# The dense feed-forward part run in step with the sliding-window attention, with a new layout of the PSUM banks

**Profiler page.** One profiled execution on the slowest core, in us unless ns is written; L12 is line 12 of the kernel. 1 busy time (PEld: TensorE's weight loads), 2 busy tenths in 40 slices (PEclk: granted clock), 3 DMA queues, 4 the chain that ended last, 5 costly groups with the idle time before them and its releaser, 6 DMA issues.

```text
span 805.3 us, 16804 instructions
## 1 busy us (share of the span) xinstructions
PE 648.0 (80%) x5346; PEld 448.6 (56%) x5346; DVE 532.9 (66%) x1480; ACT 469.0 (58%) x1248; POOL 417.6 (52%) x385
## 2 busy tenths in 40 slices
PE   1588776776748668999989999988999999999950
PEld 0344464773325335555655565554566799998940
DVE  6989963826685878788888888845555443333328
ACT  2543303581637668999988998974342365565530
POOL 4884100661377759988767777745000054554430
PEclk9889976555968969999999999998999999999985
DMA  8143000000014797438646630002000022222229
GB/s 279 38 111 106 21 27 0 1 0 3 17 37 143 223 205 156 70 58 120 87 67 88 87 53 2 3 1 105 1 0 1 21 69 75 67 69 66 75 84 269
DMA packets 77798, 58.56 MB, mean 73 GB/s; under 512 B 6688, under 2 KB 73760, under 8 KB 77472
## 3 DMA queue, kind: packets, MB, share of 16 engines
q1 hardware_dynamic: 73312, 48.69, 27.3%
q0 software_dynamic: 4416, 8.99, 3.6%
HBM read 34.82 MB, written 22.83 MB: 72 GB/s over the span
## 4 chain that ended last, share of the span: by engine, by line
PE 28%; DVE 27%; issue 13%; DMA 13%; ACT 10%; POOL 7%; SPq 1%; POOLq 0%; ACTq 0%; DVEq 0%
DMA y_by_choice<-BIG,DSTI 10%; DVE PS L1581 5%; PE PS L893 4%; PE PS L856 3%; PE PS L857 3%; POOL SM L554 2%; DVE NM L1583 2%; PE PS L626 2%; ACT SM L1094 2%; DVE ACC L1677 2%; POOL x_sorted L526 2%; PE PS L582 2%; PE PS L803 2%; PE PS L793 2%; ACT BIG L1022 2%
## 5 line engine op out<-in xcount | busy, mean ns | idle before, releaser
L1094 ACT ACTIVATE SM<-PS,NM 128x128 f32<-128x128 f32 x512 | 156.0, 382 | 26.4 <-DVE NM L1583 24.4
L573 POOL DMA_INDIRECT y_by_choice<-BIG,DSTI x72 | 69.0, 959 | 154.7 <-DVE BIG L1671 147.6
L554 POOL TENSOR_TENSOR SM<-SM,M 128x512 f32<-128x512 f32 x86 | 109.6, 1277 | 36.8 <-ACT SM L1102 31.0
L1581 DVE COPY_PREDICATED PS<-M,PS 128x512 f32<-128x512 uint32 x120 | 82.8, 690 | 29.4 <-PE PS L793 28.9
L1164 ACT ACTIVATE BIG<-PS,CO 128x256 f32<-128x256 f32 x144 | 63.7, 473 | 55.9 <-PE PS L914 55.9
L1583 DVE TENSOR_REDUCE NM<-PS 128x4 f32<-128x512 f32 x128 | 88.4, 691 | 4.4
L458 POOL TENSOR_TENSOR RS<-VE,MH 128x8 f32<-128x8 f32 (+1 forms) x25 | 41.1, 1650 | 95.5 <-DVE VE L1202 70.8
L803 PE MATMUL PS<-M,SM 128*128 128x128 f32 x512 | 86.4, 293 | 0.1
L526 POOL DMA_INDIRECT x_sorted<-BIG,PJI x64 | 64.8, 1012 | 39.9 <-DVE PJI L1518 23.4
L1102 ACT COPY SM<-PS 128x512 f32<-128x512 f32 x128 | 79.1, 618 | 2.2 <-PE PS L803 1.2
L922 PE MATMUL PS<-BIG 128*128 128x128 f32 x576 | 70.8, 276 | 1.1 <-DVE BIG L1671 1.0
(11 more groups left out here) (290 smaller groups left out, 1320.9 us busy)
## 6 DMA issues: line engine op xcount, KB each, us to landing
x_sorted<-SM SPq DMA_DIRECT2D x7, 715.0 KB, 5.1
BIG<-x_sorted SPq DMA_DIRECT2D x37, 130.0 KB
BIG<-y_by_choice SPq DMA_DIRECT2D x16, 256.0 KB, 5.2
BIG<-k_parts SPq DMA_DIRECT2D x28, 144.0 KB
q_parts<-SM SPq DMA_DIRECT2D x8, 384.0 KB, 3.2
k_parts<-R SPq DMA_DIRECT2D x8, 384.0 KB, 3.4
BIG<-q_parts SPq DMA_DIRECT2D x32, 96.0 KB
BIG<-k_parts SPq DMA_DIRECT2D x32, 96.0 KB
```

What stands on the lines that cost most here:

```text
L554: nc.gpsimd.tensor_tensor(PC4[i % R3], PT4[i % R3], m2["maskcur"].unsqueeze(1).broadcast_to([P, HQ, P]), ALU.mult).then_inc(pc_ready, 1)
L573: pool.indirect_dma_start(y_dram, bass.IndirectOffsetOnAxis(ap=DSTI[:, t:t + 1], axis=0), YB[t], None).then_inc(y_sent[t], 16)
L1094: last = A(P4[i % R3][:, h, :], PSQ[i % 2][:, h, P:2 * P], ACT.Exp, bias=NM[:, i % 2, h:h + 1])
L1581: st(V.copy_predicated(cur, maskp, NGT if first else prev))
```

**Starting point.**

- median of 3 runs: 810.14 us (809.42 to 813.62)
- profiled execution, its own time / span: 807.04 / 805.3 us
- mean granted TensorE clock: 0.893
- busy over the span: PE, DVE, ACT, POOL: 80%, 66%, 58%, 52%
- 340 to 440 us (attention): PE, DVE, ACT, POOL busy: 91.96, 86.16, 89.42, 77.99 us; clock 0.98
- 545 to 625 us (feed-forward): PE, DVE, ACT, POOL busy: 76.27, 42.26, 28.23, 10.61 us; clock 0.96

**Computes.**

```python
def sliding_attn(x, Wqkv, Wo):        # 16 heads of width 8, window 128
    ...                               # q, k, v by chunks of 128 queries; keys: chunk before and own chunk
    scores = einsum('bhcqd,bhckd->bhcqk', qc, kk) / sqrt(8)
    mask = (kidx <= W + j) & (kidx >= j + 1) & ((kidx >= W) | (cidx > 0))
    attn = softmax(where(mask, scores, finfo.min), axis=-1)
    return linear(einsum('bhcqk,bhckd->bhcqd', attn, vv), Wo)

def glu_ffn(x, Wgate, Wup, Wout):     # 128 -> 512 -> 128
    return linear(silu(linear(x, Wgate)) * linear(x, Wup), Wout)
x = x + sliding_attn(rmsnorm(x), Wqkv, Wo)
x = x + glu_ffn(rmsnorm(x), Wgate, Wup, Wout)
x = x + moe(x)
```

**Change tried.** The feed-forward part no longer follows the attention. Beginning at step 30, each group of 4 chunks takes 16 steps of the same loop, behind the attention work of the step: input transpose in step 0 of the 16, a gate matmul in steps 2, 5, 8 and 11, an up matmul in steps 3, 6, 9 and 12, a quarter of the down projection in steps 14, 15 and in the next two. Six of the eight groups start and end before step 128; the loop now has 161 steps instead of 139. The banks are dealt anew: one bank (0) for the scores against the previous chunk, two (1, 2) in turns for those against the own chunk, one (3) for the transposed weights, two (4, 5) for gate and up (5 also takes the down projection, 4 the input transpose); 6 and 7 stay.

The scores are eight matmuls of 128 columns instead of four of 256, in four parts. Waits of PE on semaphores that PE itself raises (`prev_half`, `cur_half`) stand between the parts, and bank 0 must have been merged by VectorE (`merged`) before the next step writes it. The normalization's row scale goes from ScalarE to GpSimd, its root comes by groups instead of quarters, and the load of the experts' rows no longer waits for the feed-forward part.

```diff
-            def scores(i):
-                if i >= 2:
-                    pe.wait_ge(p_ready, i - 1)
-                for b in range(2):
-                    for a in range(2):
-                        rows = slice(64 * a, 64 * a + NPART * DH)
-                        last = mm(bank[2 * (i % 2) + a][:, b * 2 * P + lo:(b + 1) * 2 * P],
-                                  QS[r][rows, ...],
-                                  KS[r][rows, hq * 2 + b, k0 + lo:k0 + 2 * P], start=True, stop=True)
-                last.then_inc(s_ready, 1)
+            def some_scores(i, a, at, dst):
+                ...
+                for b in range(2):
+                    last = mm(dst[:, 2 * a + b, :], QS[r][rows, ...],
+                              KS[r][rows, hq * 2 + b, k0:k0 + P], start=True, stop=True)
+                return last
+            def scores_begin(i):
+                ...
+                if i >= 1:
+                    pe.wait_ge(merged, i)
+                if not starts_batch(i):
+                    some_scores(i, 0, 0, PREV).then_inc(prev_half, 1)
+            def scores_go_on(i):
+                if i >= 2:
+                    pe.wait_ge(p_ready, i - 1)
+                some_scores(i, 0, P, CUR[i % 2]).then_inc(cur_half, 1)
+                if not starts_batch(i):
+                    pe.wait_ge(prev_half, sum(not starts_batch(n) for n in range(i + 1)))
+                    some_scores(i, 1, 0, PREV)
+            def scores_end(i):
+                pe.wait_ge(cur_half, i + 1)
+                some_scores(i, 1, P, CUR[i % 2]).then_inc(s_ready, 1)
             def weights_turn(i):
                 pe.wait_ge(p_ready, i + 1)
-                if i >= 2:
-                    pe.wait_ge(pts_ready, i - 1)
+                if i >= 1:
+                    pe.wait_ge(pts_ready, i)
...
             pe.wait_ge(zero_bank, 1)
-            for i in range(N + LAG):
+            for i in range(LAST):
                 if i < N:
-                    scores(i)
+                    scores_begin(i)
+                    scores_go_on(i)
                 if 2 <= i <= N + 1:
                     weights_turn(i - 2)
+                if i < N:
+                    scores_end(i)
...
+                g, k, ahead = ff_step(i)
+                if g is not None:
+                    if k == 0:
+                        ff_turn(g)
+                    if 2 <= k <= 11 and k % 3 == 2:
+                        ff_gate(g, k // 3)
+                    if 3 <= k <= 12 and k % 3 == 0:
+                        ff_up(g, k // 3 - 1)
+                    if k >= FU - 2:
+                        ff_down(g, k - FU + 2)
+                if ahead is not None and k < 2:
+                    ff_down(ahead, k + 2)
...
-            for g in range(NG + 2):
-                if 1 <= g < NG:
-                    ff_turn(g)
-                if 1 <= g <= NG:
-                    gate_up(g - 1, range(2, NF) if g == 1 else range(NF))
-                ...
@@ VectorE
-                prev, cur = PSQ[r][:, :, 0:P], PSQ[r][:, :, P:2 * P]
-                st(V.copy_predicated(cur, maskp, NGT if first else prev))
-                st.wait()
+                cur = CUR[r]
+                V.copy_predicated(cur, maskp, NGT if first else PREV).then_inc(merged, 1)
+                dve.wait_ge(merged, i + 1)
```

More of the change, by code:

```diff
@@ L40 @@
          + [("x1", 0), ("x1", 1), ("x1n", 0), ("x1", 2), ("x1n", 1), ("x1", 3), ("x1n", 2), ("x1n", 3)]
-         + [("x2", q) for q in range(4)] + [("x3", q) for q in range(4)])
+         + [("x2", q) for q in range(4)] + [("x3", g) for g in range(NG)])
 LN_EPS, RMS_EPS, MOE_EPS = 1e-5, 1e-6, 1e-6
@@ L67, in quarter, with group, norm_tiles @@
     return slice(q * QT, (q + 1) * QT)
+def group(g):
+    return slice(g * TG, (g + 1) * TG)
+def norm_tiles(of, q):
+    return slice(0, 1) if of == "slots" else group(q) if of == "x3" else quarter(q)
 def places(pack):
@@ L283, in build @@
         NGT = NGT_t[:, :].rearrange("p (h k) -> p h k", h=HQ)
-        PSQ = [PS[:, 2 * r:2 * r + 2, :].rearrange("p b (h k) -> p (b h) k", h=2) for r in range(2)]
+        PREV = bank4[0]
+        CUR = [bank4[1], bank4[2]]
+        TURN = 3
         zero_col = cst[:, 4:5]
@@ L292, in build @@
         vd_ready, ao_ready, aoT_ready, aoTs_ready, at_ready, x3_done = sem("vd_ready"), sem("ao_ready"), sem("aoT_ready"), sem("aoTs_ready"), sem("at_ready"), sem("x3_done")
[L295 to L302, removed]
+        XF = SM[:, 1024:1536].rearrange("p (t c) -> p t c", t=TG)
+        xfT, th_t = SM[:, 1536:2048], SM[:, 2048:2560]
+        t1_t = R2[:, 0:512]
+        hf_t = [R2[:, 512:1024], R2[:, 1024:1536], M1[:, 0:512], M1[:, 512:1024]]
+        xf_ready, xfT_ready, xfTs_ready, ff_ready, ff_used = (
+            sem("xf_ready"), sem("xfT_ready"), sem("xfTs_ready"), sem("ff_ready"), sem("ff_used"))
+        fg_ready, fg_used, fu_ready, fu_used, th_ready, merged = (
+            sem("fg_ready"), sem("fg_used"), sem("fu_ready"), sem("fu_used"), sem("th_ready"), sem("merged"))
+        prev_half, cur_half = sem("prev_half"), sem("cur_half")
         MW1 = BIG[:, 0:NTOK].rearrange("p (e h) -> p e h", e=E)
@@ L346, in build, with ff_step, starts_batch, ff_banks @@
         N = NT * NQ
-        LAG_SUMS, LAG_HEADS, LAG_PROJ, LAG = 6, 7, 8, 11
+        LAG_SUMS, LAG_HEADS, LAG_PROJ = 6, 7, 8
+        FF_LAG = 30
+        FU = TG * NQ
+        LAST = FU * (NG - 1) + FF_LAG + FU + 3
+        def ff_step(i):
+            g, k = divmod(i - FF_LAG, FU)
+            return (g if 0 <= g < NG else None), k, (g - 1 if 0 <= g - 1 < NG else None)
+        def starts_batch(i):
+            return i // NQ % (NT // B) == 0
+        def ff_banks(n):
+            return (1, 2) if n >= NF * (NG - 2) and n % 2 == 1 else (4, 5)
+        def ff_turn_bank(g):
+            return 3 if g == NG - 1 else 4
+        def ff_down_bank(g):
+            return 6 if g == NG - 1 else 0 if g == NG - 2 else 5
         EARLY_ROWS = 48
@@ L412, in _ @@
                 load_pair(i)
-                if 6 <= i < 6 + E:
-                    e = i - 6
+                if i >= NT // 2 - E:
+                    e = i - NT // 2 + E
                     if e == 0:
@@ L420, in _ @@
             sp.dma_start(MW2, moe_w2).then_inc(ld_w2, 16)
-            sp.wait_ge(ff_ready, NG - 1)
             sp.wait_ge(ends_ready, 1)
@@ L452, in root @@
             def root(of, q):
-                sl = slice(0, 1) if of == "slots" else quarter(q)
+                sl = norm_tiles(of, q)
                 pool.wait_ge(var_ready, root_no(of, q))
@@ L542, in v_difference, with third_root, dense_rows, sum_rows @@
                                         ALU.subtract).then_inc(vd_ready, 1)
+            def third_root(g):
+                root("x3", g)
+            def dense_rows(g):
+                if g == 0:
+                    for n in range(2):
+                        pool.wait_ge(q_out[n], 16 * NG // 2)
+                if g >= 1:
+                    pool.wait_ge(xfT_ready, g)
+                pool.wait_ge(rstd_ready, root_no("x3", g))
+                nc.gpsimd.tensor_tensor(XF, XN[:, group(g), 0:C], RS[:, group(g)].unsqueeze(2).broadcast_to([P, TG, C]),
+                                        ALU.mult).then_inc(xf_ready, 1)
+            def sum_rows(g):
+                nc.gpsimd.tensor_tensor(ACC[:, group(g), :], ACC[:, group(g), :], XN[:, group(g), 0:C],
+                                        ALU.add).then_inc(x3_added, 1)
             v_difference(0)
@@ L547, in _ @@
                     sort_row(EARLY_ROWS + i // 2)
-                if i >= QT * NQ + LAG and (i - LAG) % (QT * NQ) == 0:
-                    q = (i - LAG) // (QT * NQ) - 1
-                    root("x3", q)
+                g, k = divmod(i - FF_LAG + 6, FU)
+                if g >= 0 and k < 3:
+                    (third_root, dense_rows, sum_rows)[k](g)
                 pool.wait_ge(pts_ready, i + 1)
@@ L557, in _ @@
                     v_difference(i // NQ + 1)
[L558 to L562, removed]
+            third_root(NG - 1)
+            dense_rows(NG - 1)
+            sum_rows(NG - 1)
             pool.wait_ge(ends_ready, 1)
@@ L776, in _ @@
             meet(pe, 4)
-            def scores(i):
+            def some_scores(i, a, at, dst):
                 c, hq = i // NQ, i % NQ
+                r = (c // 2) % RP
+                rows = slice(64 * a, 64 * a + NPART * DH)
+                k0 = (c % 2) * P + at
+                for b in range(2):
+                    last = mm(dst[:, 2 * a + b, :], QS[r][rows, hq * 2 + b, (c % 2) * P:(c % 2 + 1) * P],
+                              KS[r][rows, hq * 2 + b, k0:k0 + P], start=True, stop=True)
+                return last
+            def scores_begin(i):
+                c = i // NQ
                 r = (c // 2) % RP
@@ L784, in scores @@
                     pe.wait_ge(k_in[r], n)
+                if i >= 1:
[3 more added lines that the diff above has]
+            def scores_go_on(i):
                 if i >= 2:
```

(144 more changed lines are left out.)

**After the run.** New time over old: 1.072, so slower.

The change makes the kernel slower: 866.97 us, median of four runs (862.62 to 873.99), against 809.78 us for the kernel before in the same comparison. The ratio is 1.072, 95% interval 1.0665 to 1.0774, that is 57 us more.

The account below looks back on a forecast made before the run. The prediction took PE to bound both attention and feed-forward: 12 us more for 30 steps, 30 us for six groups, about 3 us for the last two, some 7 us back, +38 us; 848 us, range 812 to 878 us.

Parts of the forecast that it names:

- PE was full, so moving work under the attention fills little: Attention steps of 1.84 us keep PE's queue full; a feed-forward group, 11.56 us, nearly all PE, mostly adds work.
- The form of the scores: Scores in each attention step take 0.6 us instead of 0.32 us; a step without feed-forward work becomes about 2.3 us.
- the lost overlap of the row halves: In each step's scores, the two row halves no longer overlap; part of the 0.6 us instead of 0.32 us.
- PE's wait for its own first half: In each step's scores, PE waits for its first row half; part of the 0.6 us instead of 0.32 us.
- the wait for the merge: One step's merge must end before the next begins: some 1.1 us after the last score, only 0.65 us filled.
- 30 steps cost 12 us more: Attention steps without feed-forward work, about 2.3 us each: 30 of them cost 12 us more.
- The six interleaved groups: Feed-forward groups inside attention: 16 steps take 47 us against 41 us; less idle time filled, 5 us each, 30 us.
- the end: Last two groups cost about 3 us more; some 7 us return from the feed-forward's start and earlier expert-row load.
- idle time filled: Feed-forward work inside the attention fills some idle time, bringing each of six groups to 5 us more.
- 3 us of loss there on single banks: The last two feed-forward groups run nearly alone, about 3 us more through single banks and shorter overlap.

**Why the prediction was right in direction, and where it was too small.**

**The main cause.** The new layout of the scores costs the time, and the interleaving hardly gives any back. With the layout and the score order alone, and the feed-forward part left behind the attention, the kernel took 873.06 us against 808.31 us, 65 us more; the whole change took 866.97 us against 809.78 us, 57 us more. In that layout one bank holds scores of both row halves of the array, so PE may not write the second half before the first has ended, and it waits for its own matmuls. One such wait, put into the kernel before with its old banks, cost 46 us (854.01 us); the same order of matmuls without the wait cost nothing (808.52 us), and eight short matmuls in place of four cost nothing either (805.10 us). With the layout kept and only the first wait made needless, by placing the two halves in two banks, the kernel took 846.64 us instead of 873.06 us.

Part of the price came through TensorE's clock, which returned to full later in the kernels with such a wait: of the 65 us some 12 us, an estimate (the 17 us that the first twelve steps lost, less 12 times the 0.44 us by which a later step is longer). The 40 us over the kernel before that are left with the first wait gone were not taken apart by a run: they hold the second piece of the scores, the second wait, the single banks and part of the clock. The single bank for the turned weights shows little: with the layout alone, PE's transposes waited 0.9 us for ScalarE between 335 and 600 us.

The Trainium skill, page "TensorEngine Tiling (Array Packing)", section "Restrictions and Gotchas", says that different row tiles cannot access the same PSUM bank at once and that software must synchronize; the kernel's waits are there for that. No run here breaks the rule, so the runs show only what keeping it costs.

**PE was full, so moving work under the attention fills little.** Right. The prediction read PE's queue as full in the attention, 1.84 us a step, and the feed-forward group of 11.56 us as nearly all PE. After the change 16 steps with a group in them take 48.1 us, the mean of the six groups (47.2 to 48.5 us); the same steps with the layout alone take 37.7 us. A group so costs 10.4 us inside the attention and 11.56 us alone: 1.2 us saved, 7 us for six groups. The medians of the two kernels differ by 6 us the same way, though by themselves within noise. There was little idle time of PE in the attention to fill: 15.4 of the 220.8 us of steps 12 to 127 in the kernel before.

**The form of the scores.** The prediction put three things under it: the lost overlap of the row halves, PE's wait for its own first half, and the wait for the merge; together 0.6 us for the scores and a step of 2.3 us. The step came out at 2.36 us, so the size was right, but by luck, as two errors cancel: the scores took 0.77 us and not 0.6 us, and the merge, which was to end every step, held up PE's matmuls for only 7.1 us in 31 steps (layout alone, 335 to 600 us). The lost overlap was wrong: both matmuls of one half first, then both of the other, took 0.33 us as before. The wait for the merge was sized too large: with a second bank, so that PE waits for the merge of the step before last, the kernel with the layout alone went only from 873.06 to 868.44 us. What was missing is that the scores come in two pieces around the transposes. The second piece takes 0.21 us in the trace, 128 times 27 us (an estimate). No run joined the two pieces, so that this term is the second largest is argued from the trace and not shown by a run.

**The step that failed: "30 steps cost 12 us more".** Here the forecast took a step as 2.3 us and the 30 steps before the first feed-forward group at full clock. Its own figures, 2.3 less 1.84 us, 30 times, give 14 us. The first 30 steps took 83.1 us instead of 58.4 us, 25 us more. The form at full clock explains 12 us of it, as forecast (30 times 2.36 us less the 58.4 us of before). The rest is for the most part TensorE's clock: the first twelve of those steps took 39.7 us, where twelve at 2.36 us would take 28.3 us, 11 us less. The windows view, one row for the kernel after and two for the kernel before (us; busy time with count of PE, PEld, DVE, ACT, POOL; granted clock; DMA share; GB/s):

```profile
282.00:330.00 48.00, 39.67 (x293) 22.35 (x293) 21.54 (x38) 24.35 (x74) 24.17 (x23) 0.50 0.61 129
```

```profile
282.00:296.00 14.00, 8.07 (x61) 4.19 (x61) 8.86 (x15) 7.87 (x26) 6.28 (x7) 0.52 0.97 212
296.00:340.00 44.00, 39.71 (x567) 24.27 (x567) 35.11 (x68) 40.38 (x132) 41.75 (x39) 1.00 0.66 127
```

After the change the attention's start runs at the lower level, 1.2 GHz, for 48 us; before, for 14 us.

**The groups and the end.** The six interleaved groups were forecast at 30 us more and the end at 4 us less. From step 30 to the last transposes the kernel after needs 290.8 us. The kernel before needs 185.0 us for the same steps, and six groups of 11.56 us are 69.4 us: 36 us more. That is 6 us a group, which the forecast's own 47 against 41 us gave too; the 1 us a group that it then took off for idle time filled did not come. From there to the experts it is 34.7 us, against 108.9 us less those 69.4 us, that is 5 us less. The forecast put 3 us of loss there on single banks, but the last two groups have two pairs of banks in turns for gate and up (`ff_banks` in the kernel: 4 and 5, 1 and 2). No run parts the end's terms. With 1 us at the start the terms sum to 25 + 36 - 5 + 1 = 57 us, 2 us over the difference of the spans, which the experts' part gives back; the forecast had 12 + 30 - 4 = 38 us.

**What to carry to other kernels.**

Before moving a stage under another, ask which engine both fill; if it is the same one, the move earns only that engine's idle time, and whatever the move needs (here fewer banks for the scores) must cost less than that. Matmuls of different row halves want banks of their own: sharing one bank made PE wait for the end of its own matmul, 0.33 us each time here at full clock, while four extra matmuls cost nothing. A wait of an engine on itself may show only as longer pieces, or as idle time with no cause named, so read the distance from one piece's start to the next.

**What the runs showed of the hardware.**

- In the kernel before with one wait a step between the row halves, PE's wait for the end of its own matmul took 0.33 us at full clock (37.5 us in 112 waits); the median of one such matmul there was 269 ns, so the rest is some 0.07 us. The Trainium skill, page "TensorE: Matmul & The Clock Gate", section "Single matmul latency", gives (398 + N) / 2.4 ns at full clock for a matmul of 128 rows, an estimate of 272 ns for N = 256. The trace's median agrees within 2%, at 48 rows; but the profile models the ends of matmuls, so this is weak support.
- The clock's return to full depended on the form of the scores. The record of the granted clock has half clock from about 281 us to 294.9, 295.1 and 295.6 us in the three kernels with the old banks and no wait for itself, to 325.4, 326.2, 329.0 and 330.2 us in the four that have such a wait inside the first or only score piece, and to 311.2 us in the one with the row halves of the previous chunk in two banks. Up to its return PE was busy for 39.67 of 48 us in the kernel after and for 8.07 of 14 us in the kernel before. The Trainium skill, page "TensorE: Matmul & The Clock Gate", section "Part 1: The HAM clock gate", says that activity releases the throttle; the trace agrees that it comes back during the work. Why it comes back later with PE's wait for itself was not tested.
- Eight score matmuls of 128 columns took as long as four of 256 (0.32 us for the piece), weight loads included.
